# A two-choice expert layer between two attentions: chunks 1 to 3 gated as one group, all four normalised ahead of the steps

**Trace summary.** The page is one execution under the profiler, slowest core; times in us unless marked ns, Lnnn a source line. Parts: engine busy times, 40 slices in busy tenths (PEclk is TensorE's granted clock), DMA queues, the critical chain, the costliest instruction groups (busy, mean ns, idle before and its releaser), DMA issues.

```text
span 1917.6 us, 33585 instructions
## 1 busy us (share of the span) xinstructions
PE 1778.4 (93%) x14036; PEld 731.8 (38%) x14036; DVE 1112.0 (58%) x1839; ACT 1164.6 (61%) x1354; POOL 85.3 (4%) x98
## 2 busy tenths in 40 slices
PE   1679999999997657899999999999999999999998
PEld 1633333333332536533333333333333333333346
DVE  3063232432224147567777777676767676778887
ACT  1369999999996323555555555555555555555542
POOL 4320000010000130000000000000000000000000
PEclk7889999999998778899999999999999999999999
DMA  7100000000000130000000000000000000000000
GB/s 210 52 17 1 1 1 1 1 12 1 1 1 6 41 73 1 1 1 1 1 1 1 1 1 1 2 1 1 1 1 2 1 1 2 1 1 2 1 1 24
DMA packets 35680, 22.70 MB, mean 12 GB/s; under 512 B 12355, under 2 KB 32334, under 8 KB 35522
## 3 DMA queue, kind: packets, MB, share of 16 engines
q1 hardware_dynamic: 33474, 16.54, 3.4%
q0 software_dynamic: 2048, 3.93, 0.7%
HBM read 13.39 MB, written 7.34 MB: 11 GB/s over the span
## 4 chain that ended last, share of the span: by engine, by line
PE 57%; DVE 1%; issue 0%
PE banks L1992 24%; PE banks L2019 23%; PE banks L2042 2%; PE banks L2034 2%; PE banks L2097 2%; PE banks L2119 1%; PE banks L2074 1%; PE banks L2068 1%; PE banks L2132 1%; DVE x_tokens L1944 0%; PE banks L2081 0%; PE banks L846 0%; PE banks L2109 0%; PE banks L2087 0%; DVE ln_stats L332 0%
## 5 line engine op out<-in xcount | busy, mean ns | idle before, releaser
L1843 ACT ACTIVATE s_a_probs<-banks 128x1024 f32<-128x1024 f32 x512 | 524.3, 1024 | 424.9 <-PE banks L1992 417.6
L1992 PE MATMUL banks<-s_a_q_rows,s_a_k_rows 64*64 64x512 f32 x4096 | 536.3, 594 | 1.8 <-PEq L1459 1.8
L2019 PE MATMUL banks<-s_a_probs,s_a_values 64*64 64x512 f32 x4096 | 532.8, 591 | 0.7 <-DVE s_a_weighted L1903 0.7
L1962 DVE TENSOR_TENSOR s_a_part_sum<-s_a_probs,s_a_part_sum 128x1024 f32<-128x1024 f32 x384 | 452.7, 1220 | 79.6 <-ACT s_a_probs L1843 79.5
L1030 ACT ACTIVATE s_a_probs<-banks 128x1024 f32<-128x1024 f32 x512 | 477.0, 1056 | 20.7 <-PE banks L1231 18.1
L1256 PE MATMUL banks<-s_a_probs,s_a_v_strip 128*32 128x512 f32 x2048 | 272.8, 605 | 0.4 <-ACT s_a_probs L1030 0.2
L2019 PEld LDWEIGHTS banks<-s_a_probs,s_a_values 64*64 64x64 f32 x4096 | 153.6, 133 | 288.5 <-issue 265.3
L1992 PEld LDWEIGHTS banks<-s_a_q_rows,s_a_k_rows 64*64 64x64 f32 x4096 | 150.2, 133 | 260.4 <-issue 247.1
L1231 PE MATMUL banks<-s_a_q_rows,s_a_k_rows 32*128 32x512 f32 x1024 | 179.9, 495 | 2.0 <-DVE s_a_q_rows L1057 1.2
L1907 DVE RECIPROCAL s_a_inverse<-banks 128x512 f32<-128x512 f32 x32 | 107.4, 3357 | 89.1 <-PE banks L2034 89.1
L1231 PEld LDWEIGHTS banks<-s_a_q_rows,s_a_k_rows 32*128 32x128 f32 x1024 | 77.9, 181 | 191.3 <-ACT s_a_probs L1030 127.1
(11 more groups left out here) (320 smaller groups left out, 1362.8 us busy)
## 6 DMA issues: line engine op xcount, KB each, us to landing
t_w_all<-in_L_ffn_w_dram SPq DMA_DIRECT2D x1, 2048.0 KB, 12.0
x_tokens<-in_L_attn_x_dram SPq DMA_DIRECT2D x4, 256.0 KB, 3.7
t_slot_rows_a<-t_token_rows SPq DMA_DIRECT2D x1, 1024.0 KB, 5.9
t_slot_rows_b<-t_token_rows SPq DMA_DIRECT2D x1, 1024.0 KB, 18.6
t_w_all<-in_L_ffn_w_dram SPq DMA_DIRECT2D x2, 512.0 KB, 5.6
s_t_dispatched_rows_a<-t_slot_rows_a SPq DMA_DIRECT2D x4, 256.0 KB, 3.5
t_expert_rows_a<-s_t_expert_rows_a SPq DMA_DIRECT2D x8, 128.0 KB, 1.8
s_t_dispatched_rows_b<-t_slot_rows_b SPq DMA_DIRECT2D x4, 256.0 KB, 4.2
```

The source lines that it names most:

```text
L1843: nc.scalar.activation(probs[:, n % PROBS, :, :], ps[:, bank:bank + 2, :], ACT.Exp, scale=SCALE)\
L1962: nc.vector.tensor_tensor(part_sum[:, j % 2, :, :], probs[:, (it * NT + j) % PROBS, :, :], other, ALU.add)\
L1992: ins = nc.tensor.matmul(ps[half(c), bank, :], k_rows[half(s), par, kt * P + D * c:kt * P + D * (c + 1)], q_rows[half(s), it % 2, :], star ...
L2019: last = nc.tensor.matmul(ps[half(s), ACC + r, :], values[half(r), pair % 2, j, half(s)], probs[half(r), n % PROBS, s, :], start=(j == 0), ...
```

**Timings so far.**

| | us |
|---|---|
| median of 3 runs | 1925.97 (1921.46 to 1927.45) |
| the profiled execution's own time | 1919.73 |
| its span | 1917.6 |
| TensorE busy in the span | 1778.4 (93%) |
| VectorE busy | 1112.0 (58%) |
| ScalarE busy | 1164.6 (61%) |
| chunk 0's first added row (start of the block's VectorE work) | 687.03 |
| first `down` of the 32 steps | 711.72 |
| last group of `down` records ends (783.61 + 1.98) | 785.59 |

**Reference program.**

```python
x = x + 0.5 * _L0_ffn_ref(_layernorm(x), ...)       # 1: top-1 experts
x = x + _L0_attn_ref(_layernorm(x), ...)            # 2: attention, 16 heads of 8
x = x + 0.5 * _L0_ffn_ref(_layernorm(x), ...)       # 3: top-1 experts again
x = x + 0.5 * _L1_ffn_ref(_layernorm(x), ...)       # 4: top-2 experts (the change)
x = x + _L1_attn_ref(_layernorm(x), ...)            # 5: attention, 16 heads of 64
x = x + 0.5 * _L1_ffn_ref(_layernorm(x), ...)       # 6: top-2 experts again

def _L1_ffn_ref(x, router_w, w1, w2):               # E = 8, C = 128, D_FF = 128
    logits = x_flat @ router_w.T
    weights, indices = jax.lax.top_k(jax.nn.softmax(logits, axis=-1), 2)
    hidden = jax.nn.relu(jnp.einsum('nc,ecf->nef', x_flat, w1))
    out_all = jnp.einsum('nef,efc->nec', hidden, w2)
    sel = jnp.take_along_axis(out_all, indices[:, :, None], axis=1)
    return jnp.sum(sel * weights[:, :, None], axis=1)
```

**Modification.** The block's order is changed. Chunks 1 to 3 are one group for the gates, in place of chunk 1 and chunks 2 and 3. All four chunks are normalised ahead of the first choice of gates, and chunks 2 and 3 are transposed at n = 1 and 3 in place of 6 and 12. ScalarE runs one exponential of a constant before its first rows, and the gates' exponential stands before chunk 1's rows. The load of the attention weights waits until all gathered rows are back. TensorE waits for the gathered rows of chunk 0 and then runs three products whose result nobody reads.

```diff
@@ -1476,7 +1476,7 @@
             pieces = [("q", 0), ("k", 0), ("k", 1), ("v", 0), ("v", 1), ("k", 2), ("v", 2), ("k", 3), ("v", 3)]
 
             second = k.top_b
-            top_c = Top2(k, "c", prep, [(0, TPC), (TPC, 2 * TPC), (2 * TPC, NT)])
+            top_c = Top2(k, "c", prep, [(0, TPC), (TPC, NT)])
 
             norms = [ChunkNorm(k, f"c{i}", prep) for i in range(2)]
             xn_c = psb("xn_c", [P, 2, TPC, M])
@@ -1486,6 +1486,7 @@
             c_up_done, c_hidden_ready, c_down_done, c_added = (sem("c_up_done"), sem("c_hidden_ready"), sem("c_down_done"),
                                                                sem("c_added"))
             bias_added = sem("bias_added")
+            first_exp = psb("first_exp", [P, 1])
 
             def piece_bank(i):
                 return 2 + i % 2
@@ -1505,6 +1506,7 @@
 
             @block.sync
             def _(sp):
+                sp.wait_ge(second.returned[LAST], TPC * 16)
                 load_attention_weights(k, sp)
 
             @block.gpsimd
@@ -1553,6 +1555,8 @@
                         nc.scalar.activation(fourth[:].rearrange("r g e -> r (g e)"), power_banks(), ACT.Square)\
                             .then_inc(power_left, 1)
 
+
+                nc.scalar.activation(first_exp[:], k.ones[:, 0:1], ACT.Exp)
                 rows(0)
                 turn_in(0)
                 for n in range(len(steps)):
@@ -1560,22 +1564,16 @@
                     if n >= HIDDEN:
                         act.wait_ge(c_down_done, n - HIDDEN + 1)
                     nc.scalar.activation(hidden_c[:, n % HIDDEN, :], ps[:, n % 4, :], ACT.Relu).then_inc(c_hidden_ready, 1)
-                    if n == 3:
+                    if n == 1:
+                        top_c.weigh_gates(act, 0)
                         rows(1)
-                        top_c.weigh_gates(act, 0)
                         turn_in(1)
-                    if n == 10:
+                    if n in (8, 10):
+                        rows(2 + (n - 8) // 2)
+                    if n in (9, 11):
+                        turn_in(2 + (n - 9) // 2)
+                    if n == 12:
                         top_c.weigh_gates(act, 1)
-                    if n == 11:
-                        rows(2)
-                    if n == 12:
-                        turn_in(2)
-                    if n == 14:
-                        rows(3)
-                    if n == 16:
-                        turn_in(3)
-                    if n == 17:
-                        top_c.weigh_gates(act, 2)
                     if n == 18:
                         act.wait_ge(k.a1_loaded, 96)
                         nc.scalar.activation(w_b[:], w_all[:, 0:2, :, :], ACT.Copy).then_inc(w_cut, 1)
@@ -1621,21 +1619,15 @@
 
                 normalize(0)
                 normalize(1)
+                normalize(2)
                 top_c.shift(dve, 0, PROJ)
+                normalize(3)
                 top_c.choose(dve, 0)
                 for n, (c, e) in enumerate(steps):
-                    if n == 2:
-                        normalize(2)
                     if n == 5:
                         top_c.shift(dve, 1, PROJ)
-                    if n == 6:
+                    if n == 7:
                         top_c.choose(dve, 1)
-                    if n == 10:
-                        normalize(3)
-                    if n == 14:
-                        top_c.shift(dve, 2, PROJ)
-                    if n == 15:
-                        top_c.choose(dve, 2)
                     if n in (18, 22, 27):
                         normalize({18: 4, 22: 5, 27: 6}[n])
                     dve.wait_ge(c_down_done, n + 1)
@@ -1723,6 +1715,10 @@
                     last.then_inc(piece_done, 1)
 
                 pe.wait_ge(k.t2_loaded, 48)
+                pe.wait_ge(second.returned[0], TPC * 16)
+
+                for _ in range(3):
+                    nc.tensor.matmul(ps[:, 4, :], k.ident[:], k.xnT[:, 0:CH], start=True, stop=True)
                 turn(0)
                 up(0)
                 up(1)
@@ -1738,20 +1734,16 @@
                         up(ups)
                         ups += 1
                     down(n)
-                    if n == 1:
-                        logits(1, 2)
-                    if n == 6:
-                        pe.wait_ge(top_c.logits_read, 2)
-                        turn(2)
-                    if n == 12:
-                        pe.wait_ge(c_xT_ready, 3)
-                        turn(3)
-                    if n == 13:
-                        logits(2, NCH)
+                    if n in (1, 3):
+                        m = 2 + (n - 1) // 2
+                        pe.wait_ge(c_xT_ready, m)
+                        turn(m)
+                    if n == 4:
+                        logits(1, NCH)
                     if n in (21, 25, 29):
                         m = NCH + (n - 21) // 4
                         if m == NCH:
-                            pe.wait_ge(top_c.logits_read, 3)
+                            pe.wait_ge(top_c.logits_read, 2)
                         else:
                             pe.wait_ge(c_xT_ready, m)
                         turn(m)
```

**Effect.** Run time went down by 0.97%.

| | before | after |
|---|---|---|
| median of the runs (4 each), us | 1924.38 (1921.46 to 1927.45) | 1906.12 (1903.67 to 1906.91) |
| span of the profiled execution, us | 1917.6 | 1905.0 |
| last operation on the expert rows starts (VectorE) | 675.00 | 675.99 |
| chunk 0's first added row | 687.03 | 685.66 |
| first `down` | 711.72 | 708.66 |

The ratio is 0.9903, with a 95% interval from 0.9883 to 0.9923: 18.3 us between the medians. The two traces differ by 12.6 us. From the last operation on the expert rows to the first score the block takes 129.26 us before and 114.49 us after, 14.8 us less; the 1.0 us by which it starts later and 1.2 us lost behind it lie outside this block, and no run here looks for their cause.

What follows compares the result with a forecast made beforehand. Single steps passed among TensorE, VectorE and ScalarE, with TensorE done before the long attention, move the kernel's end one for one. 12.5 + 2 + 1 = 15.5 us, from 1926 to 1910.5 us, 8 times in 10 between 1904 and 1918.5.

Steps and rivals of the forecast that it cites:

- The waits for rows: TensorE's waits for chunk 3's rows after n = 12 (3.98 us) and chunk 2's rows at 726.57 (2.50 us) both go.
- The clock: TensorE from 740.86 to 752.78, after the 3.98 us wait: work at clock 0.50 took 11.9 us; 6 us lost would go.
- so all three go: Between the up and down steps: waits of 3.98 and 2.50 us and 6 us of slow clock vanish, 12.5 us together.
- The start of the block: Before the first choice: VectorE's waits filled, table load off the chain, first return perhaps 1 us earlier; counted 2 us.
- The dropped third choice: Third choice of gates, 4 us on VectorE, goes; counted 1 us, since TensorE's 1.75 us per step outlast VectorE's 1.13.
- The way to lose: Before chunk 1 is turned: TensorE idles over 4 us, clock falls, about 6 us; a second fall at n = 1 to 4: 1927 us.

**Why the prediction was right, and where it was not.**

The main cause of the gain is the new order, above all the early normalising and transposing of chunks 2 and 3: TensorE no longer waits for their rows (5.7 us less), and half of its slow clock goes with the waits (3.4 us). With the new order alone, without the delayed weight load, the early products and the early exponential, the kernel took 1905.6 us; with all of it 1906.1 us; the kernel before took 1922.3 us beside the former and 1924.4 us beside the latter. The early normalising was not run apart from the rest of the order.

**The waits for rows.** The prediction took 3.98 + 2.50 us of TensorE's waits for normalised rows away. They went from 6.48 to 0.81 us, 5.7 us. Right.

**The clock.** The prediction said that TensorE's slow stretch behind the longest wait goes entirely, for 6 us: "so all three go". This step failed. That stretch did go, but the time at 1.2 GHz between the first and the last down step only fell from 13.7 to 6.8 us, worth 3.4 us in place of 6, because a new stretch opened behind the router's twelve products of 8 columns, which the merging of the gates' groups puts in one run. That those waits cost clock as well as time was right: with the old order and four products whose result nobody reads put in the longest wait, the rows came no sooner and the kernel still took 1914.7 us against 1922.3 us. That the run of small products brings the new stretch is supported by six traces: in all four traces with the twelve together (the changed kernel, the order alone, without the early products, with the early load) the clock fell 2.0 to 3.3 us after they began, and with the same products in fours it did not fall there, nor with three groups of gates, which have four and eight together.

**The start of the block.** Counted at 2 us; in the traces the first down step comes 4.05 us sooner after the last expert rows. The gathers return 2.4 us sooner (1 us was counted): with the weights loaded at once again, the first rows were added 11.8 us after the last expert rows, against 9.7 us. The other part was not in the forecast: it went by the waits of VectorE before the first choice of gates (which did start at 706.9 us, near the 707 forecast), while the first down step comes behind TensorE's wait for chunk 1's rows. That wait fell from 2.31 to 0.85 us, because ScalarE now makes these rows behind the second step and not the fourth. This term was sized too small by half. In whole-kernel time, though, the delayed load, the early products and the early exponential added nothing beyond the order: 1906.1 against 1905.6 us. In the traces the start is 1.8 us shorter with them, but the slow stretch behind the router's products is 6.8 us long in place of 3.4, and the steps take 1.5 us more.

**The dropped third choice.** Counted at 1 us of gain. TensorE's waits on VectorE fell from 4.6 to 3.2 us, but not for that reason: with three groups in the new order these waits were 2.9 us, and the kernel took 1901.6 us, 4.6 us less than the changed kernel by the medians. By the ratios to the kernel before, timed beside each, the two are not apart (0.9891 and 0.9903, with overlapping intervals); in the traces the 32 steps take 60.0 us with three groups and 63.6 us with two. So two groups in place of three is likely the part of the change that costs, and it does not show a gain.

**The way to lose.** The prediction feared that the clock, once up early, falls while TensorE waits for chunk 1. In the changed kernel the clock had fallen at 692.5 us, so the first four up steps were not quick; it rose at 702.7 us, and the wait for chunk 1 was then only 0.85 us and left it up. With the weights loaded early it did happen: a wait of 3.27 us, then a mean clock of 0.72 from 704 to 710 us, which made the five up steps there 1.7 us longer (6 us was feared), and 1909.7 us in all.

**The sum.** Terms of 12.5 + 2 + 1 = 15.5 us were forecast; the block shortened by 14.8 us in the traces, 9.1 us of it from waits and clock (for 12.5), 4.05 us at the start (for 2), 1.4 us on VectorE (for 1). The errors offset one another, so that the sum came near is in part luck. The measured 1906.1 us lies 4.4 us below the forecast 1910.5 us. Most of that is the starting time: 1926 us was the median of three runs of the kernel before, and 21 later runs had medians of 1922.1 and 1922.3 us, from which the same sum gives 1906.7 us. What the runs gain beyond the traced 14.8 us (1.3 us against the later medians, 3.5 us against the first) has no place in the two traces. Single runs of the kernel before lie 11 us apart (1916.1 to 1927.5), and their time goes with the clock granted over the whole run: five of its 21 later runs, at 0.964, took 1916.1 to 1918.2 us, the other sixteen, at 0.959 to 0.962, 1920.2 to 1926.5 us, and the traced one, at 0.962, 1919.7 us; the changed kernel had 0.965 to 0.967. So most runs of the kernel before had more slow clock than the traced one; in which stretches stays open.

**What to carry to other kernels.**

Where engines hand each other single steps, prepare the inputs of the later chunks in the idle time ahead of the first step: it removes the waits and the slow clock that follows them. Price a wait of TensorE by both, and after the change look for where the clock falls next, as the traces with one slow stretch removed often had a shorter one elsewhere. Merging small pieces of work to save instructions on an engine that has room may cost more on TensorE than it saves: here the clock fell 2.0 to 3.3 us after a run of 24 narrow records began, in four traces of four, and not behind runs of 16 or 8 with wide products between them, in two of two.

**What the runs showed of the hardware that was not expected.**

The granted clock fell in a stretch in which TensorE counted as busy all the time. In the changed kernel it was 1.00 from 710 to 718 us; then came 24 records of 8 columns in 3.43 us, with waits of 0.53 and 0.28 us before them, and it went to 0.50 at about 719.8 us, until 726.6 us. The Trainium skill, in "TensorE: Matmul & The Clock Gate", section "What's actually happening", says that the gate lets the full clock through according to how busy the array has been recently, and that slow is its default; this trace shows its two levels, and a fall without a long wait, in the midst of narrow products that fill the time. The Trainium skill, in "TensorE: Matmul & The Clock Gate", section "A second HAM failure mode: psum-queue depth-cycling", tells of a clock that swings when many short idles stand between groups of products. Here the short waits alone do not do it: the same 0.53 and 0.28 us stand ahead of the router's products with these in fours, and the clock stayed at 1.00; whether the twelve together would take it down without the two waits, no run here shows.

Waits of like length did not act alike. One of 2.50 us for chunk 2's rows left the clock at 1.00 in the kernel before, and the same wait was followed by 3.4 us at 0.50 in the kernel with four products put into the old order's longest wait, which stands 11 us further on and so cannot be the reason; a wait of 2.06 us, when the router's products stood in fours, was followed by 3.4 us at 0.50 too. Nor did the clock rise alike: from the first transposition it took 11.0 us in the kernel before, 10.6 us with the new order alone and 6.2 us in the changed kernel without its three early products, over the same sequence of transpositions, up steps and router products. Slow stretches of 3 to 7 us thus come and go from trace to trace, and medians of several runs have to stand beside them.

In the changed kernel, three products ahead of a wait raised the clock without holding it: 1.00 at 690 to 692 us, 0.50 from 692.5 to 702.7 us.
